# Readout product of state and rotation table on VectorE instead of GpSimd

## What was changed

The product of `state` and `tab2` is issued on VectorE directly behind the scan of each half. The wait of the next group's scan for the readout goes, since both are now on one engine in order. The waits for `tab2` and for the free buffer of `z` move along. On GpSimd `readout` is gone; the product that builds `rmat`, which was made after the first readout of round 1, is now the first thing of round 1.

```diff
-            def readout(g):
-
-                for h in range(2):
-                    s = slice(h * HALF, (h + 1) * HALF)
-                    pool.wait_ge(state_ready, 2 * g + h + 1)
-                    if g == 0 and h == 0:
-                        pool.wait_ge(tab2_ready, 2)
-                    if g >= 2 and h == 0:
-                        pool.wait_ge(xc_ready, 2 * (g - 1))
-                    nc.gpsimd.tensor_tensor(z[:, g % 2, s], state[:, s], tab2[:, s], ALU.mult).then_inc(z_ready, 1)
-                    if g == 1 and h == 0:
-
-                        pool.wait_ge(modb_copied, NG + 1)
-                        nc.gpsimd.tensor_tensor(rmat[:, :, 0:DM], modb[:, :, 1, :],
-                                                cent[:, :].unsqueeze(1).broadcast_to([P, NG, DM]), ALU.mult
-                                                ).then_inc(rmat_d, 1)
+            def gate_rows():
+                pool.wait_ge(modb_copied, NG + 1)
+                nc.gpsimd.tensor_tensor(rmat[:, :, 0:DM], modb[:, :, 1, :],
+                                        cent[:, :].unsqueeze(1).broadcast_to([P, NG, DM]), ALU.mult
+                                        ).then_inc(rmat_d, 1)
...
             for r in ROUNDS[1:-1]:
-                if there(r):
-                    readout(r)
+                if r == 1:
+                    gate_rows()
                 if r == 0:
                     pool.wait_ge(modb_copied, 2)
                     residual(0)
...
                     V.tensor_tensor(drive[:, s], bh_bank[:, :], tab[:, s], ALU.mult).then_inc(drive_ready, 1)
                     dve.wait_ge(drive_ready, 2 * g + h + 1)
                     init = 0.0 if h == 0 else state[:, HALF - 1:HALF]
-                    if g >= 1:
-                        dve.wait_ge(z_ready, 2 * (g - 1) + h + 1)
                     V.tensor_tensor_scan(state[:, s], col(RR).broadcast_to([P, HALF]), drive[:, s], init,
                                          ALU.mult, ALU.add).then_inc(state_ready, 1)
                     dve.wait_ge(state_ready, 2 * g + h + 1)
+                    if g == 0 and h == 0:
+                        dve.wait_ge(tab2_ready, 2)
+                    if g >= 2 and h == 0:
+                        dve.wait_ge(xc_ready, 2 * (g - 1))
+                    V.tensor_tensor(z[:, g % 2, s], state[:, s], tab2[:, s], ALU.mult).then_inc(z_ready, 1)
```

## What the kernel has to compute

```python
mod = (silu(c) @ wmod).reshape(4, 6, 1, -1)       # sa, ca, ga, sb, cb, gb; gates kept >= 0.25 in size
h = layernorm(x) * (1 + ca) + sa
Bu = einsum('bld,nd->bln', h, b_bar)              # complex, 64 states
hs = scan(h_t = h_{t-1} * a_bar + Bu_t)
y = einsum('bln,dn->bld', hs, C_mat).real + D * h
x = x + ga * (layernorm(h + y) * gamma + beta)
h = layernorm(x) * (1 + cb) + sb
e = argmax(h @ Wg + bg); w = softmax(h @ Wg + bg)[e]
x = x + gb * w * (silu(h @ W1[e] + b1[e]) @ W2[e] + b2[e])
```

## The kernel as it stood

| | |
|---|---|
| three runs | 236.36, 236.97, 236.99 us (median 236.97) |
| span of the profiled execution | 237.1 us |
| PE busy | 166.8 us (70%) |
| VectorE (DVE) busy | 147.0 us (62%) |
| ScalarE (ACT) busy | 126.0 us (53%) |
| GpSimd (POOL) busy | 138.8 us (59%) |
| readout on GpSimd, L420 | 8 x 1300 ns, 10.4 us |
| first expert gather starts | at 124.34 us |

### Profiler output for the unedited kernel

One profiled execution on the slowest core, in us unless ns is written; L12 is line 12 of the kernel. 1 busy time (PEld: TensorE's weight loads), 2 busy tenths in 40 slices (PEclk: granted clock), 3 DMA queues, 4 the chain that ended last, 5 costly groups with the idle time before them and its releaser, 6 DMA issues.

```text
span 237.1 us, 4194 instructions
## 1 busy us (share of the span) xinstructions
PE 166.8 (70%) x1059; PEld 137.1 (58%) x1060; DVE 147.0 (62%) x462; ACT 126.0 (53%) x392; POOL 138.8 (59%) x140
## 2 busy tenths in 40 slices
PE   0918499768566675660123999999999999989910
PEld 0505187257255454550122999998998888878810
DVE  3698992895999999789950244454544454444310
ACT  3494467863962554759500656566565555545500
POOL 6980264854757425714007577777777777777730
PEclk9999958797999689777555799999999999999975
DMA  4699700000039700321974523324333333334100
GB/s 124 158 313 336 226 0 1 0 3 0 1 90 164 105 0 1 110 69 66 297 173 115 151 76 112 96 84 107 102 98 89 91 110 96 89 104 108 33 4 0
DMA packets 23095, 23.13 MB, mean 98 GB/s; under 512 B 2960, under 2 KB 19526, under 8 KB 23080
## 3 DMA queue, kind: packets, MB, share of 16 engines
q1 hardware_dynamic: 19104, 12.77, 21.6%
q0 software_dynamic: 3744, 9.79, 14.8%
q10 hardware_dynamic: 232, 0.40, 0.6%
HBM read 14.54 MB, written 8.86 MB: 99 GB/s over the span
## 4 chain that ended last, share of the span: by engine, by line
DVE 26%; PE 25%; POOL 15%; issue 13%; DMA 7%; ACT 3%; POOLq 0%; DVEq 0%; SPq 0%; ACTq 0%
PE bank L892 7%; PE bank L876 7%; DVE state L1109 4%; POOL out_x L491 4%; POOL hg L486 4%; POOL hT L486 4%; DMA rows<-pay 3%; DVE st L951 3%; DVE OB L1190 3%; PE bank L755 2%; PE bank L757 2%; DVE drive L1104 2%; DMA hT<-rows,gidx_i 2%; DMA hg<-rows,gidx_i 1%; DVE gated L1122 1%
## 5 line engine op out<-in xcount | busy, mean ns | idle before, releaser
L673 ACT ACTIVATE xn<-bank,gated 128x128 f32<-128x128 f32 x156 | 44.6, 368 | 28.4 <-PE bank L876 28.4
L491 POOL DMA_INDIRECT out_x<-gated,sidx_i x39 | 40.1, 1027 | 14.4 <-issue 11.9
L892 PE MATMUL bank<-W2s,xn 128*128 x312 | 45.2, 288 | 0.0
L876 PE MATMUL bank<-gated 128*128 128x128 f32 x312 | 44.2, 287 | 0.0
L1299 DVE COPY gated<-W1s 128x516 f32 x39 | 19.3, 494 | 34.0 <-PE bank L876 20.5
L876 PEld LDWEIGHTS bank<-gated 128*128 128x128 f32 x312 | 39.5, 199 | 0.9 <-issue 0.4
L892 PEld LDWEIGHTS bank<-W2s,xn 128*128 128x128 f32 x312 | 37.7, 191 | 2.6
L486 POOL DMA_INDIRECT hg<-rows,gidx_i x20 | 19.9, 994 | 20.7 <-DMA rows<-pay 14.9
L420 POOL TENSOR_TENSOR tabs<-state,tabs 128x512 f32<-128x512 f32 x8 | 10.4, 1300 | 24.0 <-DVE state L1109 14.1
L666 ACT COPY gated<-bank 128x128 f32<-128x128 f32 x39 | 10.4, 267 | 23.9 <-PE bank L868 23.1
L486 POOL DMA_INDIRECT hT<-rows,gidx_i x19 | 18.8, 987 | 5.8 <-issue 5.2
(11 more groups left out here) (227 smaller groups left out, 316.1 us busy)
## 6 DMA issues: line engine op xcount, KB each, us to landing
rows<-pay SPq DMA_DIRECT2D x4, 1028.0 KB, 6.4
x<-in_L_attn_u SPq DMA_DIRECT2D x4, 512.0 KB, 5.4
W1s<-in_L_ffn_W SPq DMA_DIRECT2D x8, 256.0 KB, 6.2
W2s<-in_L_ffn_W SPq DMA_DIRECT2D x8, 256.0 KB, 6.0
rows<-modb SPq DMA_DIRECT2D x4, 512.0 KB, 9.9
out_x<-gated,sidx_i POOLq DMA_INDIRECT x39, 2.3
wm<-in_L_wmod ACTq DMA_DIRECT2D x1, 384.0 KB, 3.9
hg<-rows,gidx_i POOLq DMA_INDIRECT x20, 3.1
```

The lines of the kernel that those rows point to most:

```text
L491: nc.gpsimd.indirect_dma_start(out_rows, bass.IndirectOffsetOnAxis(ap=sidx_i[:, j:j + 1], axis=0), outb[j % 4], None, bounds_check=NTOK - ...
L673: i = nc.scalar.activation(hid[j.mod2][:, k, :], banks[2 + j.mod2][:, k * P:(k + 1) * P], ACT.Silu, bias=w1t[j.mod2][:, DH + k:DH + k + 1])
L876: i = nc.tensor.matmul(banks[2 + j.mod2][:, k * P:(k + 1) * P], w1t[j.mod2][:, k * P:(k + 1) * P], hTt[j.mod2][:, :], start=True, stop=True)
L892: i = nc.tensor.matmul(banks[6 + j.mod2][:, 0:DM], hid[j.mod2][:, k, :], W2s[:, bass.ds(e, 1), k, :].rearrange("p o d -> p (o d)"), start= ...
```

## On the chip

Change in run time: +1.4%.

| | |
|---|---|
| kernel before, first session | 236.98 us median (4 runs) |
| kernel after, same session | 240.89 us median (4 runs: 240.23, 240.49, 241.29, 243.86) |
| ratio after to before | 1.0145, 95% interval 1.0073 to 1.0217 |
| span of the profiled execution | 239.2 us (timed at 241.29), before 237.1 us |

The kernel after was timed again in a later session: 242.14 us beside 237.26 us, ratio 1.0124 (1.0057 to 1.0191). The medians are over all executions, while the ratios leave out those more than 1.5% longer than the fastest of the same kernel, which were one of four of the kernel after in the first session and three of six in the later one.

What follows compares the result with a forecast made beforehand. The prediction took VectorE to bound the kernel where the change acts, with VectorE and GpSimd holding each other up. Its terms summed to +1.6 us, drawn down to +0.9, giving 237.9 us, range 235.5 to 239.7.

Steps and rivals of the forecast that it cites:

- The premise: Between 44 and 95 us the chain of waits is nearly all VectorE instructions, and little of VectorE's time is idle.
- The new work on the bounding engine: Eight readout products added on VectorE, sized at 0.65 us each from the 0.68 us drive product: 5.2 us.
- The start: VectorE waits for the table's second half, losing 1.1 us of overlap, spends 0.65, regains a 1 us stall: +0.8 us.
- Round 1: Readout on the chain shrinks from 1.29 to 0.65, one more stands ahead, rmat lands before the first: +0.4 us.
- Round 2: GpSimd's readout leaves the chain, shift and residual adds overlap differently: -1.5 + 1.3 = -0.2 us, perhaps down to -1.5.
- Round 3: The shift collides with choose; two readouts cost 1.3 us and only 0.7 comes back: +0.6 us.
- The terms: Start and rounds 1 to 3 come to +1.6 us; the last round and the 39 expert tiles are unchanged.
- the possible gain in round 2: A deeper gain in round 2, perhaps down to -1.5 us instead of -0.2.
- the drawing down: The deeper gain possible in round 2 draws the likeliest total from +1.6 to +0.9 us.

## Looking back

### Why the forecast had the direction and not the size

**Main cause.** The readout products on GpSimd were also its pacemaker. With them gone, its independent operations (the residual add, the shift, the `rmat` product) start as soon as their data are there, 2 to 7 us earlier in their round, and hold up the readout and the choice of experts on VectorE, ahead of the second half scan whose product TensorE waits for. With only waits added on GpSimd, in the places where it used to make the products, and all products left on VectorE, the kernel took 236.73 us, 0.9986 of the kernel before (0.9947 to 1.0025); without them 240.89, 1.0145 of it. Delaying in rounds 2 and 3 alone took these from 19.9 to 18.7 and from 17.3 to 16.2 us and left round 1 as it was. (A round is counted between the first gating products of two groups on VectorE.) The new products are the other condition: with each cut from 512 to 64 columns and GpSimd's operations left early, the kernel took 238.03 us, 1.0041 of the kernel before. Either step alone brings back most of the loss, so their shares do not add up.

**How the hold-up works.** In these traces an operation of VectorE with two inputs in SBUF did not run together with a GpSimd add: the held one ended with the other, or did its work after it. A copy within SBUF was held in the same way. In round 2 of the kernel after, such a copy of 8 elements took 2.34 us and ended with the residual add; with GpSimd delayed it took 0.18. Two other kinds were not held. The eight statistics instructions, one SBUF input each, took 1.64 us with the shift beside them and 1.64 without. The `drive` product, whose one factor comes from PSUM, took 0.68 us with the residual add beside it, as everywhere else:

```profile
44.96 0.68 DVE L1093 TENSOR_TENSOR drive<-bank,tabs 128x512 f32<-128x512 f32 x1
...
44.97 2.35 POOL L401 TENSOR_TENSOR x<-x,gbeta 128x1024 f32<-128x1024 f32 x1
```

The Trainium skill, page "SBUF — State Buffer", section "Who interferes with whom", states this rule: a VectorE instruction with two SBUF inputs contends with a GpSimd instruction that reads SBUF, one with at most one SBUF input does not, outside the 2-port modes (those that use both of VectorE's pairs of ports), and a copy can be in such a mode. The trace agrees in these cases; in which mode the copy ran, no run here shows.

So a GpSimd add is cheap beside the statistics and dear beside two-input operations. In round 2 of the kernel before, the second readout ran beside the statistics. In that of the kernel after nothing does: GpSimd had finished its adds at 71.56 us and idled until 80.68, while the statistics ran from 74.14.

**The sum, step by step.**

- *The premise: from 44 to 95 us the chain of waits is nearly all VectorE's.* Too strong: in the trace of the kernel before it is VectorE for 36.3 of 51.7 us, GpSimd for 7.7 and TensorE for 3.4. That VectorE is hardly idle there was read rightly.
- *The new work on the bounding engine, sized at 0.65 us a product.* Right: 0.69 us long, 0.61 until the next instruction starts, so 1.2 us a round. It is a part of the cost, but does not make the loss by itself. With each product cut to 64 columns (0.23 us) 2.0 to 2.5 us came back, yet with hardly any product work on VectorE and none on GpSimd the kernel was no faster than before (ratio 1.0000 to 1.0081). Its one trace shows early adds holding up other instructions (the second scan of round 2 took 2.72 us in place of 1.28), but it is of an execution 2 us above its median, so how the remaining 1 us divides is not shown.
- *The start, +0.8 us, from waiting for the table.* Right: 17.8 us instead of 16.9, and with that one product back on GpSimd 16.9 again. The same instructions took 17.5 and 18.2 us in two other traces, since the table came at other times.
- *Round 1, +0.4 us, `rmat` landing ahead of the readout.* Right: held by `rmat`, the first readout took 1.58 us in place of 0.69 and put off all behind it, and the shorter second readout won back 0.6 us. Against a second profiled execution of the kernel before, round 1 grew by 0.5 us.
- *Round 2, -0.2 us (1.3 of products less 1.5 of saved readout and stalls), and perhaps down to -1.5.* This is the step that failed: the round grew by 0.64 us, from 19.21 to 19.85. The forecast saw that the shift and the residual would overlap differently, but let the saved readout outweigh that. Stalls of round 2, summed as length minus unheld length: 5.5 us before, 4.6 after, 3.8 with GpSimd delayed. So the change brings 1.2 us of products and wins only 0.9 of stalls; of the other 0.3 us, 0.16 are idle time in which VectorE waited for TensorE's late mix. With all products on VectorE, round 2 was shorter than before (18.7 us) only where GpSimd was delayed.
- *Round 3, +0.6 us, the shift colliding with choose.* Right: 17.3 instead of 16.6 us. The readout took 1.57 us and the first operation of the choice 1.28, and the stalls fell by 0.7 us, as forecast:

```profile
84.29 1.57 DVE L1103 TENSOR_TENSOR tabs<-state,tabs 128x512 f32<-128x512 f32 x1
85.78 1.28 DVE L1134 TENSOR_TENSOR lgt<-hg,cst 128x64 f32<-128x64 f32 x1
```

- *The terms made +1.6, and the possible gain in round 2 drew that down to +0.9.* There was no such gain. Against the second profiled execution of the kernel before, the four terms measured 0.8, 0.5, 0.6 and 0.7 us, together 2.6 us. Of the 1.7 us between 0.9 and 2.6, 0.8 are round 2's term and 0.7 the drawing down.

**What the trace of before hid.** The first profiled execution of the kernel before ran the mix of round 1 (TensorE's product of `z` and the output matrix) at a mean granted clock of 0.60 and lost 1.3 us by it; a second trace of the same kernel had 1.00 there and a span of 235.4 us instead of 237.1. Reading the two first traces alone one finds 1.3 us ahead of the store and 2.1 us in the span for a median that moved by 3.9.

**TensorE's clock on the way.** In the kernel after, TensorE was idle for 3.9 us for the second readout of round 2, and held behind the late choice of experts for 4.7 us ahead of the mixes of round 3; with GpSimd delayed the two waits were 0.2 and 1.4 us. After these waits the kernel after ran the mixes partly at 1.2 GHz. Its stretches of round 2 and round 3 (busy times in the order PE, PEld, DVE, ACT, POOL, then granted clock):

```profile
74.20:77.20 3.00, 2.92 (x17) 2.92 (x18) 2.83 (x18) 0.00 (x0) 0.00 (x0) 0.65 1.24 171
89.00:92.00 3.00, 3.00 (x15) 3.00 (x16) 2.93 (x7) 0.00 (x0) 0.00 (x0) 0.50 0.00 0
```

With GpSimd delayed, these mixes ran at a mean granted clock of 1.00. In this execution of the kernel after VectorE had other work meanwhile and waited only 0.16 us for the slower mix of round 2.

**What stays open.** The 2.6 us lie inside both measured intervals (1.7 to 5.1 and 1.4 to 4.5 us), but the medians moved by 3.9 and 4.9. With 2.6 us alone the kernel would have taken 239.6 us, inside the forecast range; what put the median at 240.89 was not located. Between the trace of after and the second of before, the spans differ by 3.8 us, and 1.4 us of that lie between the last norm weight and the first gather, where the rows are stored. This stretch took 7.7 us in the trace of after and 7.1 and 6.3 in those of before, but 5.9 with the first product on GpSimd, so it varies without the change. A rival that no experiment separates is TensorE's clock: one execution of the kernel after, at 243.00 us, had the same stalls on VectorE in rounds 1 to 3, but VectorE was idle there for 5.1 us instead of 2.3, waiting behind mixes that ran partly at 1.2 GHz. What part of the median's loss comes that way is not shown. Nor was the products' own cost with GpSimd delayed run.

### What to carry to other kernels

Taking work off an engine also takes away the delay that this work imposed on what follows it there. Before moving an operation, ask what the freed engine will start earlier and which instruction of the bounding engine will run beside it. If that is one it collides with, leave a wait in the old place: here it brought the whole loss back, from a ratio of 1.0145 to 0.9986. That is the time of the kernel before and no gain (0.9947 to 1.0025), so moving the products bought nothing measurable either way.

### Not expected of the hardware

- A VectorE copy of 8 bf16 elements a partition was held for 2.2 us by a GpSimd add (2.34 us against 0.18 free), and GpSimd's operations were held in turn: `rmat` took 2.07 us in the kernel after and 1.27 with GpSimd delayed. In these cases the engine whose instruction started second was the one held.
- The kernel before, unchanged, took 233.85 to 238.42 us in 17 executions of one session. One mix at a granted clock of 0.60 or of 1.00 made 1.3 us of difference, so one profiled execution is not enough to find a loss of 1%.
